# W2's additions on VectorE instead of GpSimd, one store of x placed earlier, the experts' y copied by ScalarE

### What is the reference?

```python
x = layernorm(x + time_mix(x))
# experts: the best 4 of 16 for each token, and a shared expert
routed = einsum('enh,ne->nh', einsum('eni,eih->enh', silu(g) * u, w_down), comb)
shared = silu(h @ sh_gate) * (h @ sh_up) @ sh_down
x = layernorm(x + routed + sigmoid(h @ sh_gate_w) * shared)
x = layernorm(x + attention(x))
hidden = fwht(silu(x @ W1.T) * (x @ W3.T))
x = layernorm(x + hidden @ W2.T)
```

### What was edited?

VectorE does the six additions of W2, spread over the first pass of the shared expert, which is unrolled for it on that engine (one addition, two, one and two in front of the fourth chunk of its four tiles); GpSimd does none. In the last group of the time mixing the store of the group before is issued ahead of the weights' part 5 instead of behind part 7. In the experts' stage ScalarE copies y out of PSUM, as the last thing that it does for a tile, and VectorE no longer does.

```diff
--- before.py
+++ after.py
@@ -238,9 +238,10 @@
                 sp.dma_start(k.x[:, bass.ds(i * (GROUP * H), GROUP * H)],
                              res[:, :, :].rearrange("p t h -> p (t h)")).then_inc(x_kept, 16)
 
-            def body(i, keep=True):
+            def body(i, keep_at=PARTS):
                 for n in range(PARTS):
-
+                    if n == keep_at:
+                        keep_x(i - 1)
                     wait(sp, w_pol, i if n >= 2 else i - 1, f"lo{(n - 2) % PARTS}")
                     sp.dma_start(wraw[:, n % 2, :], k.d_moe[:, bass.ds(i * (PARTS * WCOLS) + n * WCOLS, WCOLS)])\
                         .then_inc(w_loaded[n % 2], 16)
@@ -253,12 +254,13 @@
                         for c in range(1, ACCS):
                             rows = k.d_acc[c][bass.ds(i * GTOK + P, GTOK)]
                             sp.dma_start(rows.rearrange("(p r) h -> p (r h)", r=GROUP), zeros).then_inc(filled, 16)
-                if keep:
+                if keep_at == PARTS:
                     keep_x(i - 1)
 
-            body(0, keep=False)
-            with sp.Fori(1, GROUPS) as i:
+            body(0, keep_at=None)
+            with sp.Fori(1, GROUPS - 1) as i:
                 body(i)
+            body(GROUPS - 1, keep_at=5)
             keep_x(GROUPS - 1)
             sp.wait_ge(x_kept, 16 * (GROUPS + 1))
             sp.wait_ge(filled, 16 * (LOADS_AHEAD + ACCS + GROUPS * (FILLS + ACCS - 1)))
@@ -971,17 +973,6 @@
             pool.wait_ge(x_turned, 1)
             nc.gpsimd.tensor_copy(xc[:, 0, :], k.x[:, 0:H]).then_inc(copied, 1)
 
-            def add_w2():
-                pool.wait_ge(w2_loaded, 32)
-                source, out = k.w2_in, k.w2_sum
-                for n, h in enumerate((1, 2, 4)):
-                    a, b = ([v.rearrange("p (a s h) n -> p a s (h n)", s=2, h=h)[:, :, s, :] for s in range(2)]
-                            for v in (source, out))
-                    nc.gpsimd.tensor_tensor(b[0], a[0], a[1], ALU.add)
-                    nc.gpsimd.tensor_tensor(b[1], a[0], a[1], ALU.subtract).then_inc(w2_added, 1)
-                    pool.wait_ge(w2_added, n + 1)
-                    source, out = out, source
-
             def scatter(i, q, j, c):
                 u = q * PAIR + c
                 if j == 0:
@@ -1001,7 +992,6 @@
                             pool.sem_inc(spread, 1)
 
             if shared:
-                add_w2()
                 body(0)
                 with pool.Fori(1, ITERS) as i:
                     body(i)
@@ -1105,9 +1095,23 @@
                 dve.sem_inc(split_lo, 2)
             dve.wait_ge(x_hi, 1)
             nc.vector.tensor_tensor(xlo[:, 0, :], ps[:, 7, 0:H], xhi[:, 0, :], ALU.subtract).then_inc(x_lo, 1)
-            with dve.Fori(0, ITERS) as i:
+
+            def add_w2(n, half):
+                if n == half == 0:
+                    dve.wait_ge(w2_loaded, 32)
+                source, out = ((k.w2_in, k.w2_sum), (k.w2_sum, k.w2_in))[n % 2]
+                a, b = ([v.rearrange("p (a s h) n -> p a s (h n)", s=2, h=2 ** n)[:, :, s, :] for s in range(2)]
+                        for v in (source, out))
+                if n:
+                    dve.wait_ge(w2_added, 2 * n)
+                nc.vector.tensor_tensor(b[half], a[0], a[1], (ALU.add, ALU.subtract)[half]).then_inc(w2_added, 1)
+
+            def body(i, first=False):
                 for j in range(STEPS):
                     u, c = j // C, j % C
+                    if first and c == 3 and j < U * C:
+                        for add in ADDS[u]:
+                            add_w2(*add)
                     if shared and j < U * C and c == 1:
                         dve.wait_ge(split_hi, i * U + u + 1)
                         nc.vector.tensor_tensor(split[:, u, H:2 * H], xc[:, u % 2, :], split[:, u, 0:H], ALU.subtract)
@@ -1162,6 +1166,12 @@
                         nc.vector.tensor_scalar(mine, res[:, s, :], mv[:, s, 0:1], rstd[:, s:s + 1],
                                                 ALU.subtract, ALU.mult).then_inc(chain, 1)
 
+            ADDS = [[(0, 0)], [(0, 1), (1, 0)], [(1, 1)], [(2, 0), (2, 1)]]
+            if shared:
+                body(0, first=True)
+            with dve.Fori(1 if shared else 0, ITERS) as i:
+                body(i)
+
 def expert_stage(nc, k):
 
 
@@ -1360,7 +1370,13 @@
                 nc.scalar.activation(hhi[:, par, :], ps[:, 4 + par, 0:EXPERT_BLOCKS * P], ACT.Copy)\
                     .then_inc(h_hi.sem, 1)
 
-            for c in (x_copied, sil_done, h_hi):
+            def keep(n, i, s, first):
+                wait(act, down_done, n)
+                if not (first and s < YRING):
+                    act.wait_ge(added[s % ACCS], additions(i, s) - 16 * (YRING // ACCS))
+                nc.scalar.activation(y[:, s % YRING, :], ps[:, 6 + s % 2, 0:H], ACT.Copy).then_inc(y_done.sem, 1)
+
+            for c in (x_copied, sil_done, h_hi, y_done):
                 c.start(act)
             for b in range(W2_BANKS):
                 act.wait_ge(w2_folded, b + 1)
@@ -1371,12 +1387,18 @@
             copy_x(2, 0)
             silu(1, 1)
             split_hi(0, 0)
-            with act.Fori(0, ITERS) as i:
+
+            def body(i, first=False):
                 for s in range(BODY):
                     n = i * BODY + s
                     silu(n + 2, s % 2)
                     copy_x(n + 3, (s + 3) % 2)
                     split_hi(n + 1, (s + 1) % 2)
+                    keep(n, i, s, first)
+
+            body(0, first=True)
+            with act.Fori(1, ITERS) as i:
+                body(i)
 
         @block.vector
         def _(dve):
@@ -1406,13 +1428,7 @@
                 nc.vector.tensor_tensor(hlo[:, par, :], ps[:, 4 + par, 0:EXPERT_BLOCKS * P], hhi[:, par, :],
                                         ALU.subtract).then_inc(h_lo.sem, 1)
 
-            def keep(n, i, s, first):
-                wait(dve, down_done, n)
-                if not (first and s < YRING):
-                    dve.wait_ge(added[s % ACCS], additions(i, s) - 16 * (YRING // ACCS))
-                nc.vector.tensor_copy(y[:, s % YRING, :], ps[:, 6 + s % 2, 0:H]).then_inc(y_done.sem, 1)
-
-            for c in (hid_done, h_lo, y_done, masked, weighed):
+            for c in (hid_done, h_lo, masked, weighed):
                 c.start(dve)
             for b in range(W2_BANKS):
                 dve.wait_ge(w2_hi, b + 1)
@@ -1424,16 +1440,14 @@
             hidden(1, 1, 1)
             split_lo(0, 0)
 
-            def body(i, first=False):
+            def body(i):
                 for s in range(BODY):
                     n = i * BODY + s
                     weigh(n + 3, (s + 3) % RING, arrival(i, s + 3), (s + 3) % 2, (s + 3) % BODY)
                     hidden(n + 2, s % 2, (s + 2) % BODY)
                     split_lo(n + 1, (s + 1) % 2)
-                    keep(n, i, s, first)
-
-            body(0, first=True)
-            with dve.Fori(1, ITERS) as i:
+
+            with dve.Fori(0, ITERS) as i:
                 body(i)
 
 
```

### What does the profiler show before the change?

How to read it: one execution, slowest core, us unless ns; L and a number is a source line. 1 busy time by engine, 2 the same in 40 slices (tenths; PEclk the granted TensorE clock), 3 DMA queues, 4 the chain that set the end, 5 groups by cost and what they waited for, 6 DMA issues and landing times. The chain is left out here.

```text
span 1675.2 us, 35856 instructions
## 1 busy us (share of the span) xinstructions
PE 1413.0 (84%) x10378; PEld 921.0 (55%) x10379; DVE 1087.8 (65%) x2630; ACT 786.9 (47%) x1583; POOL 863.1 (52%) x730
## 2 busy tenths in 40 slices
PE   5887773599998999999944788888898996999997
PEld 2444442377776677777733455555555553666654
DVE  6988875756565677777746667676666663545555
ACT  5776764244443555555522534535454542434443
POOL 2766662556564688887850565665676771000000
PEclk9898895799999999999977899999999997999999
DMA  8546543133233688888872200200000000000000
GB/s 263 160 151 217 190 161 134 55 111 108 103 109 115 126 145 140 144 144 142 140 175 88 76 2 2 76 1 2 1 2 2 1 1 0 13 13 13 25 13 26
DMA packets 101417, 142.01 MB, mean 85 GB/s; under 512 B 10832, under 2 KB 82896, under 8 KB 100944
## 3 DMA queue, kind: packets, MB, share of 16 engines
q1 hardware_dynamic: 74448, 103.01, 19.8%
q0 software_dynamic: 26880, 37.83, 12.9%
HBM read 59.42 MB, written 77.18 MB: 82 GB/s over the span
## 5 line engine op out<-in xcount | busy, mean ns | idle before, releaser
L1661 POOL TENSOR_TENSOR moe_lo<-moe_lo,moe_hi 128x512 f32<-128x512 f32 x192 | 252.8, 1332 | 187.4 <-ACT moe_lo L1856 185.0
L1330 POOL DMA_INDIRECT acc<-ex_y,ex_token x144 | 224.9, 1562 | 70.6 <-issue 44.7
L1856 ACT ACTIVATE moe_lo<-ps 128x512 f32<-128x512 f32 x192 | 114.3, 597 | 179.2 <-PE ps L1772 177.4
L1907 DVE TENSOR_REDUCE at_top<-ps 128x2 f32<-128x512 f32 (+1 forms) x204 | 130.5, 680 | 68.9 <-PE ps L1726 67.0
L989 POOL DMA_INDIRECT slots<-sh_rows,sh_slot x128 | 123.4, 964 | 88.0 <-DVE sh_slot L1116 54.5
L1767 PE MATMUL ps<-at_q,moe_hi 128*128 128x512 f16 x384 | 120.4, 397 | 27.9 <-ACT moe_lo L1856 18.6
L2101 POOL COPY ff_xc<-x 128x1024 f32 x9 | 10.3, 1139 | 219.4 <-PE ps L2114 210.1
L1355 ACT ACTIVATE ex_sil<-ps 128x176 f32<-128x176 f32 x146 | 46.3, 317 | 151.0 <-PE ps L115 151.0
L113 PE MATMUL ps<-tm_xhi,l_hi 128*128 128x512 f16 x192 | 81.4, 424 | 41.1 <-POOL tm_xlo L282 29.1
L113 PE MATMUL ps<-ff_xhi,l_hi 128*128 128x512 f16 x256 | 98.0, 383 | 2.4 <-DVE ff_xlo L2195 2.4
L114 PE MATMUL ps<-ff_xhi,l_lo 128*128 128x512 f16 x256 | 97.9, 382 | 0.0
(11 more groups left out here) (291 smaller groups left out, 4425.2 us busy)
## 6 DMA issues: line engine op xcount, KB each, us to landing
ex_rows<-slots SPq DMA_DIRECT2D x150, 144.5 KB
slots<-x SPq DMA_DIRECT2D x72, 289.0 KB, 4.5
tm_wraw<-in_moe SPq DMA_DIRECT2D x64, 186.0 KB, 2.4
acc<-x SPq DMA_DIRECT2D x16, 512.0 KB, 5.7
moe_lo<-acc SPq DMA_DIRECT2D x8, 1024.0 KB, 6.9
acc<-x SPq DMA_DIRECT2D x35, 128.0 KB, 7.4
x<-tm_res SPq DMA_DIRECT2D x8, 512.0 KB, 3.4
moe_hi<-acc SPq DMA_DIRECT2D x4, 1024.0 KB, 10.7
```

Source lines behind the costliest of these rows:

```text
L1330: nc.gpsimd.indirect_dma_start(k.d_acc[s % ACCS], bass.IndirectOffsetOnAxis(token[:, s:s + 1], 0), y[:, s % YRING, :], None, compute_op=AL ...
L1661: nc.gpsimd.tensor_tensor(pr[:, v % RING_P, :], ex[:, v % RING_E, :], bias[:, g, t - kt, :, :].rearrange("p r n -> p (r n)"), ALU.mult)\
L1856: nc.scalar.activation(ex[:, v % RING_E, :], ps[:, 3 + v % 2, :], ACT.Exp, scale=SCALE)\
L1907: nc.vector.tensor_reduce(top[:, t, g, r0:r0 + heads], ps[:, 1 + u % 2, :].rearrange("p (r n) -> p r n", r=heads), AX_X, ALU.max).then_inc ...
```

### What were the times without the change?

| | before |
|---|---|
| median of 3 runs | 1674.73 us (1672.15 to 1676.69) |
| the profiled execution's own time | 1677.45 us |
| its span | 1675.2 us, mean granted clock of TensorE 0.932 |
| busy: PE / DVE / ACT / POOL | 1413.0 / 1087.8 / 786.9 / 863.1 us |
| time mixing | until about 283 us |
| router | 283 to 304 us |
| shared expert | 304.62 to about 540 us; its first VectorE instruction at 306.47 us |
| first scatter of rows by POOL in that stage | 325.29 us |
| experts | 540 to about 864 us; copies of y from 552.6 to 856.5 us |

### What was expected?

TensorE was taken to bound the shared expert's later passes (busy 26.2 of 27.2 us) and the experts' stage (49.4 of 50). Gains 7.3 + 1.2 + 0.3 = 8.8 us gave 1666 us, range 1661 to 1670.5.

### Did it help?

Faster: a run takes 0.83% less time than it did.

The changed kernel takes 1661.79 us (median of 4 runs, 1657.7 to 1662.87) against 1675.52 us (4 runs, 1672.15 to 1676.69). The ratio is 0.9917, 95% interval 0.9894 to 0.994, so 10 to 18 us are gone. Its profiled execution is the fastest of the four (1657.7 us, span 1655.9 us), and that of before (1677.45 us, span 1675.2 us) is slower than each of its four, so the two spans differ by 19.3 us, more than the medians do.

The account below looks back on a forecast made before the run.

Parts of the forecast that it names:

- main cause: Shared expert's first pass: GpSimd's W2 adds stretch VectorE's small copies, TensorE waits; excess 12.8 us, gain 7.3 us.
- what the additions would cost on VectorE: Shared expert's first pass: six additions, 7.3 us in all, about half hidden; 3.3 us stay visible.
- the copy of y: Experts' stage: moving a 0.4 us copy per tile from VectorE to ScalarE touches nothing that limits; gain 0.3 us.
- The start of the stage: Shared expert's first pass: 2.2 us of the excess stay, since TensorE enters the stage at a low clock.
- The store of x: End of time mixing: stored earlier, the residual sum starts when TensorE's output is done; 1.2 of 1.5 us arrive.
- ScalarE's table load: End of time mixing: ending at 271.75 us, it holds the next step, so 1.2 of 1.5 us arrive.
- no stall of ScalarE: Experts' stage: copy fits ScalarE's waits; feared opposite, silu delayed 0.1 us in each of 144 tiles, loses 14.4 us.

### Why the kernel got faster, and by more than forecast

The forecast was 8.8 us less, in a range of 1661 to 1670.5 us; 1661.8 us came out, 13.7 us less (10 to 18). Its direction and its main cause were right. One of its terms was clearly mis-sized, what the additions would cost on VectorE, and a second, smaller one as well, the copy of y.

- **The main cause.** In the kernel before, GpSimd did W2's six additions (2.4 us each, 14.4 us) in the shared expert's first pass, and VectorE's small copies between SBUF tiles couldn't run beside them: a copy that takes 0.17 us took 2.31. TensorE waited 8.0 us for the copies behind them, and then ran at half clock for some 6 us. The first pass took 41.1 us up to the next one's first silu, and 30.9 us with the change. Moving the additions alone made the pass 9.2 us shorter and the kernel 0.9939 (0.9922 to 0.9955) of its time; putting them back on GpSimd, one pass later, made that pass 7.4 us longer. So it is GpSimd's adding beside VectorE's copies, wherever the two meet. The Trainium skill, SBUF — State Buffer, "Who interferes with whom", says that the two engines share one pair of ports as an exclusive lock, and that a VectorE instruction with at most one SBUF input, outside its two-port modes, doesn't contend; its section "SBUF: two separate sides" counts a float32 copy between SBUF tiles among the two-port ones. With that rule the traces agree: every stretched row ends within 0.3 us of the end of a GpSimd addition, and the product that reads PSUM and one SBUF tile stayed at 0.4 us.
- **The late start of the scatters was not the cause.** With the changed kernel's first scatter held back until 21 us into the stage, and nothing on GpSimd until then, the first pass did not stretch, apart from 1.0 us by TensorE's clock. The second grew by 1.9 us, since its rows waited for buffers. In the kernel before that wait was hidden behind the stretched first pass. Had the change left the scatters late it would have given some 1.9 of its 10.2 us less in this stage.
- **The step that was mis-sized: what VectorE's additions would cost.** The forecast let 3.3 of their 7.3 us show, because two of the places have two additions in a row. With the additions left out the first pass was only 0.5 us shorter (30.32 against 30.86 us), and with GpSimd doing them a pass later it took 30.4 us. TensorE had three banks for gate products, and the down products and turns of the tile before, to work on while VectorE added: at 314.85 to 317.3 us, with two additions in a row, it was never idle. Only the last pair, near the end of the pass where nothing more can be issued, held it, 1.2 us instead of 0.7. The forecast took VectorE's idle share where it should have counted the work that TensorE had already been handed. This is 2.8 us of the 4.9 by which it was short.
- **The start of the stage.** Forecast at 2.2 us over a later pass; 2.0 measured without the additions (30.3 against 27.2, less 1.1, since the first pass is counted from VectorE's first instruction to the next pass's first silu and the forecast counted to TensorE's first product). It varies by 1 us with how long TensorE stays at half clock, until 3.2 us into the stage in the kernel before, 4 us in the changed one and 6 in two other traces.
- **The store of x.** Forecast 1.2 us: the residual sum would start 1.5 us earlier, with TensorE's output, and ScalarE's table load would hold the next step for 0.3 of it. From TensorE's turn of group 6's output to the router's first VectorE instruction the old order takes 25.4 to 25.6 us in three traces, the new one 24.1 to 24.3 in four of five (22.8 in the fifth): 1.3 us. The residual sum started when TensorE was done, as forecast. The table load was not what took the 0.3 us in the changed kernel: it ended at 270.05 us, and the statistics that the next step also needs were ready at 270.08 (the load held that step, by 0.3 us, in two of the other traces with the new order). In the changed kernel TensorE's own output came 0.2 us later behind the turn than before, so the size came out right partly by chance.
- **The copy of y.** Forecast 0.3 us, and no stall of ScalarE. From the first copy to the last it took 303.2 to 303.5 us in the three traces with VectorE and 301.8 to 302.4 us in the five with ScalarE: about 1.2 us, a second term that was too small. TensorE is busy for 49.6 of 50 us instead of 49.4. It is spread over 144 tiles and no single wait shows it; what it is made of wasn't tested. In the two profiles compared here the whole stage, to the next stage's first instruction, is only 0.6 us shorter (324.7 against 325.3 us), because TensorE began it at half clock for 6.8 us after the change and for 3.4 before; between traces with the same such start the stage is 1.3 to 1.5 us shorter with ScalarE (323.5 and 323.8 against 325.0 and 325.3 us; 324.7 to 325.1 against 326.3). Alone, the copy measured 2.5 to 6.9 us on the totals. The change without it gave 0.991 (0.9882 to 0.9938) and with it 0.9917 (0.9894 to 0.994), so these totals show no gain from it but are too wide to exclude one of that size. Where the rest of the single measurement came from stays open.
- **What is chance.** The sum of the stages that were changed is 10.2 (shared expert) + 1.3 (end of the time mixing) + 0.6 (experts) = 12.1 us, inside the measured 10 to 18. That is 3.3 us more than forecast: 2.8 by the additions, 0.2 by the start, 0.1 by the store and 0.3 by the copy, rounded. The other 1.6 of the 13.7 us by which the medians differ are not assigned to anything. The attention's loops, which nobody touched, took 506.4 to 513.6 us in eight profiles, in no order that follows the change, and the time mixing ahead of the moved store 255.7 to 258.8 us. The 5.9 us that the two profiles differ by in the attention are not the change's.

### What carries over to other kernels?

Before a piece of side work goes on GpSimd, look at which VectorE instructions run beside it: those that move data between SBUF tiles waited here for whole GpSimd additions, and a 0.2 us copy on TensorE's path then costs 2 us, and TensorE's clock after that. The same work on VectorE was not only half as long (1.22 against 2.4 us) but nearly free here (0.5 us of 7.3), because TensorE had work in hand; to price it, count the products already issued in front of each insertion and keep the longest insertions away from the end of a pass. And compare profiles stage by stage: unchanged stages moved by more than two of this change's three parts did.

### What did the runs show of the hardware that was not expected?

The hold works in the other direction too, and for a scatter that only issues a DMA. GpSimd's indirect DMA instructions take 0.96 us, but those that began while one of VectorE's additions ran took up to twice that (GpSimd's timeline of the changed kernel; additions ran from 309.73 to 310.94, 314.85 to 316.06, 316.10 to 317.32 and 321.27 to 322.48 us):

```profile
309.88 1.91 POOL L980 DMA_INDIRECT slots<-sh_rows,sh_slot  x1 [0.30 <-issue]
312.10 0.96 POOL L980 DMA_INDIRECT slots<-sh_rows,sh_slot  x1 [0.30 <-issue]
...
314.63 0.96 POOL L980 DMA_INDIRECT slots<-sh_rows,sh_slot  x1 [0.30 <-issue]
315.90 1.00 POOL L980 DMA_INDIRECT slots<-sh_rows,sh_slot  x1 [0.31 <-issue]
...
321.51 1.80 POOL L980 DMA_INDIRECT slots<-sh_rows,sh_slot  x1 [0.30 <-issue]
```

Overlap alone does not decide it, the order does. In the four traces with additions on VectorE, all 13 scatters that began inside an addition ended 0.83 to 0.85 us after it did, so one that began near its end lost nothing (1.00 us at 315.90). The scatter that began at 314.63, 0.2 us ahead of an addition, took its 0.96 us, and the addition kept its 1.22.

It cost nothing here, as GpSimd has 7 us to spare in a pass (of 27.2 us it is busy for 15.4, and the gaps of 0.3 us ahead of its 16 scatters are 4.8). The Trainium skill, SBUF — State Buffer, "SBUF: two separate sides", tells of GpSimd unable to write descriptors while VectorE holds the pair in a two-port copy; here it is behind an addition of two float32 tiles that the scatter is late. Whether the writing of descriptors was held, or the reading of the row numbers, was not tested.

In the kernel before, TensorE's granted clock fell to half behind 4 us in which it was busy for 0.33 us, and came back some 6 us later, with the engine busy all that time, so the second wait of the first pass (4.2 us) had a tail of its own. The first wait, only 0.4 us shorter, had none: the granted clock was 1.00 from 315 to 317 us.
